# Graph softmax kept in PSUM: mask added by a TensorE product, two alternating score banks

**Profile.** One profiled execution on the slowest core, in us unless ns is written; L12 is line 12 of the kernel. 1 busy time (PEld: TensorE's weight loads), 2 busy tenths in 40 slices (PEclk: granted clock), 3 DMA queues, 4 the chain that ended last, 5 costly groups with the idle time before them and its releaser, 6 DMA issues.

```text
span 497.8 us, 18247 instructions; the slowest of 8 cores (489.8 to 497.8 us)
## 1 busy us (share of the span) xinstructions
PE 359.5 (72%) x8023; PEld 213.2 (43%) x8023; DVE 400.6 (80%) x895; ACT 304.5 (61%) x555; POOL 237.7 (48%) x201
## 2 busy tenths in 40 slices
PE   0310599878787776878996777787787777997996
PEld 0210567444343443433693434444444443344555
DVE  5898984899999999998406858899999993766674
ACT  2254443368788777778313468899998888213741
POOL 2091401367688555531004375689998864110410
PEclk9999979877788899789998757778877779999977
DMA  4200227100000000000229960000000000005020
GB/s 111 86 1 1 90 44 213 24 4 2 4 4 3 3 3 4 1 4 3 52 48 299 326 214 3 3 3 3 4 4 3 3 24 1 1 1 165 6 86 5
DMA packets 15439, 23.13 MB, mean 46 GB/s; under 512 B 4128, under 2 KB 7680, under 8 KB 15360
## 3 DMA queue, kind: packets, MB, share of 16 engines
q1 hardware_dynamic: 13552, 20.60, 14.2%
q10 hardware_dynamic: 1808, 1.36, 1.0%
HBM read 19.78 MB, written 0.08 MB: 40 GB/s over the span
## 4 chain that ended last, share of the span: by engine, by line
DVE 42%; PE 35%; issue 12%; ACT 8%; DMA 2%; POOL 1%; SPq 0%; ACTq 0%; DVEq 0%; POOLq 0%
DVE work L1616 8%; PE conv_ps L1054 5%; PE conv_ps L1061 5%; PE weighed_ps L973 5%; DVE work L1601 4%; DVE mx L1609 3%; ACT work L766 3%; PE weighed_ps L1038 2%; DVE work L1623 2%; PE turned_ps L1004 2%; DVE stats L1583 2%; DVE rs L1594 2%; PE scores_ps L1014 2%; PE conv_ps L962 2%; DVE w_qkv L1398 2%
## 5 line engine op out<-in xcount | busy, mean ns | idle before, releaser
L532 POOL TENSOR_TENSOR work<-work 128x480 f16<-128x480 f32 (+1 forms) x88 | 103.6, 1198 | 61.4 <-DVE work L1537 57.3
L1054 PE MATMUL conv_ps<-work,w_nb 128*128 128x480 f32 (+1 forms) x88 | 59.4, 764 | 62.7 <-ACT work L778 59.2
L766 ACT ACTIVATE work<-weighed_ps 64x480 f32<-64x480 f32 (+1 forms) x176 | 97.4, 553 | 2.9 <-PE weighed_ps L1038 1.4
L548 POOL TENSOR_TENSOR work<-work 128x512 f16<-128x512 f32 (+1 forms) x44 | 50.0, 1136 | 89.4 <-ACT work L730 89.4
L723 ACT ACTIVATE work<-work 128x480 f32<-128x480 f32 (+1 forms) x44 | 26.2, 596 | 55.6 <-DVE work L1616 55.6
L1616 DVE TENSOR_TENSOR work<-work,mx 128x480 f32<-128x480 f32 (+1 forms) x44 | 59.9, 1361 | 0.1
L1061 PE MATMUL conv_ps<-work,w_nb 128*128 128x480 f32 (+1 forms) x88 | 58.8, 757 | 0.0
L716 ACT ACTIVATE work<-turned_ps 128x1024 f16<-128x1024 f16 (+1 forms) x44 | 44.2, 1004 | 10.4 <-PE turned_ps L1004 9.5
L1601 DVE TENSOR_TENSOR work<-scores_ps,same_point 128x480 f32<-128x480 f32 (+1 forms) x44 | 28.0, 635 | 22.7 <-PE scores_ps L1014 22.7
L1612 DVE TENSOR_TENSOR work<-work,rr 128x480 f32<-128x480 f32 (+1 forms) x44 | 45.5, 1033 | 0.1
L1054 PEld LDWEIGHTS conv_ps<-work,w_nb 128*128 128x128 f32 x88 | 16.6, 232 | 67.3 <-issue 58.8
(11 more groups left out here) (277 smaller groups left out, 703.6 us busy)
## 6 DMA issues: line engine op xcount, KB each, us to landing
w_qkv<-w_q SPq DMA_DIRECT2D x2, 2048.0 KB, 19.1
marks_area<-w_o SPq DMA_DIRECT2D x2, 2048.0 KB, 24.4
work<-key_scratch SPq DMA_DIRECT2D x4, 512.0 KB, 4.8
work<-feats SPq DMA_DIRECT2D x32, 64.0 KB, 2.3
w_up_area<-w_a SPq DMA_DIRECT2D x1, 2048.0 KB, 9.2
w_qkv<-w_a SPq DMA_DIRECT2D x1, 2048.0 KB, 8.9
w_qkv<-w_k SPq DMA_DIRECT2D x1, 1024.0 KB, 6.3
w_qkv<-w_v SPq DMA_DIRECT2D x1, 1024.0 KB, 11.7
```

Source lines behind the costliest of these rows:

```text
L532: ins = pool.tensor_tensor(over(G["d"][:, slot, g, 32 * first:], [[32, n // GROUP], [K, GROUP], [1, K]]), over(G["sorted_t"][:, b, g, cols ...
L548: pool.tensor_tensor(G["a_lo"][:, 1 - par, blocks], G["et"][:, 1 - par, blocks], G["a_hi"][:, 1 - par, blocks], ALU.subtract).then_inc(wei ...
L766: ins = act.activation(over(G["u"][rows, par, q, :], [[ROWS, STRIPS], [ROWS * STRIPS, tiles(t)], [1, ROWS]]), over(weighed_ps[rows, 0, c0: ...
L1054: pe.matmul(to, w_nb[:, L, 0, :], G["u"][:, par, 0, 0:n * K], start=True, stop=False)
```

**Old kernel.**

| what | value |
|---|---|
| time, median of 3 runs (lowest, highest) | 500.88 us (500.32, 501.49) |
| span of the profiled execution, slowest core | 497.8 us |
| spans of the 8 cores | 489.8 to 497.8 us |
| PE, DVE, ACT, POOL busy | 359.5, 400.6, 304.5, 237.7 us |
| chain that ended last | DVE 42%, PE 35%, issue 12%, ACT 8% |
| one step of the first layer, mask addition to mask addition | 163.54 to 170.00 us |
| its ScalarE operations, us each | 0.61, 1.13, 0.63, 0.56, 1.13, 1.02 |
| the same step's TensorE, at the high clock | turns 0.62, scores 0.65, conv 1.04 and 0.37, weigh 0.68, conv 1.07 |
| TensorE at the low clock (309 to 315 us) | conv 1.94 and 0.61, weigh 0.99, conv 1.97, turns 0.91, scores 0.65 |

**Computes.**

```python
allf = jnp.stack(per_method, axis=-1)            # neighbour minus centre
allf = allf[..., perm]
x = allf.reshape(B * N, k, total)                # k = 10
x16 = x.astype(jnp.float16).astype(jnp.float32)
qh = x16.reshape(B * N, k, nheads, headdim)      # headdim = 64
scores = jnp.einsum('bihd,bjhd->bhij', qh, qh) / np.float32(np.sqrt(headdim))
attn = jax.nn.softmax(scores, axis=-1)
out = jnp.einsum('bhij,bjhd->bihd', attn, qh).reshape(B * N, k, total)
fused = out @ W_lin.T + b_lin
```

**Change tried.** The mask, as bf16, is written into a score bank by a product with the identity, and both heads' scores are added to it in that same bank; the banks alternate by step instead of by head. Maximum, subtraction, exponential, sum and multiplication work on the bank in PSUM, with the subtraction's result in SBUF for ScalarE, and the multiplication's in SBUF for the transposition. The subtraction now comes before the multiplication, and `maxima_out` before the transposition. `gram` waits for the multiplication of two steps before, the second head's products for the first's.

```diff
@@ -153,6 +154,7 @@
         ident = sb("ident", [P, P], F32)
         ident16 = sb("ident16", [P, P], F16)
         same_point = sb("same_point", [P, ROWS], F32)
+        mask16 = sb("mask16", [P, ROWS], BF16)
         tie_break = sb("tie_break", [P, P], F32)
         iota = sb("iota", [P, N], F16)
         ones = sb("ones", [P, 1], BF16)
@@ -217,6 +219,7 @@
         plan_graph = [("sorted_t", (B, PAIRS, S_WIDTH), F32), ("centre_t", (B, PAIRS, NPAD), F32),
                       ("d", (2, PAIRS, GROUPS * 32), F16), ("e", (2, TILES * HEADS, 32), F32),
                       ("u", (2, PAIRS, COLS), F32), ("dt", (3, TILES, PAIRS * P), F16),
+                      ("shifted", (TILES * HEADS, ROWS), F32),
                       ("et", (2, TILES * HEADS, 32), F32), ("a_hi", (2, TILES * HEADS, 32), F16),
                       ("a_lo", (2, TILES * HEADS, 32), F16), ("h", (COLS,), F32)]
@@ -307,7 +310,8 @@
         borders_set = sem("borders_set")
 
         differences_ready, scores_ready, differences_turned, turned_moved = (sem(n) for n in ("differences_ready", "scores_ready", "differences_turned", "turned_moved"))
-        scores_masked, maxima_ready, maxima_taken_off, exponentials_ready = (sem(n) for n in ("scores_masked", "maxima_ready", "maxima_taken_off", "exponentials_ready"))
+        maxima_ready, maxima_taken_off, exponentials_ready = (sem(n) for n in ("maxima_ready", "maxima_taken_off", "exponentials_ready"))
+        mask16_ready, first_heads_scored = sem("mask16_ready"), sem("first_heads_scored")
         sums_ready, reciprocals_ready, weights_ready, weights_turned_ready = (sem(n) for n in ("sums_ready", "reciprocals_ready", "weights_ready", "weights_turned_ready"))
         weights_high, weights_low = sem("weights_high"), sem("weights_low")
         weighed, weighed_moved, convolved, convolved_moved, convolved_used = (sem(n) for n in ("weighed", "weighed_moved", "convolved", "convolved_moved", "convolved_used"))
@@ -368,6 +372,10 @@
         def tiles(t):
 
             return -(-points(t) // (GROUP * STRIPS))
+
+
+        def block_scores(t, n):
+            return scores_ps[:, t % 2, 0:ROWS * n].rearrange("p (a c) -> p a c", c=ROWS)
 
 
         def place(t, b):
@@ -579,6 +587,8 @@
 
             act.wait_ge(ident_loaded, 16)
             act.activation(ident16[:], ident[:], ACT.Copy).then_inc(ident16_ready, 1)
+            act.wait_ge(constants_loaded, 16 * 3)
+            act.activation(mask16[:], same_point[:], ACT.Copy).then_inc(mask16_ready, 1)
 
 
             act.wait_ge(input_variance, B)
@@ -719,8 +729,8 @@
 
                 def exponentials(t):
                     act.wait_ge(maxima_taken_off, base + t + 1)
-                    e = G["e"][:, t % 2, 0:tiles(t) * HEADS, 0:ROWS]
-                    act.activation(e, e, ACT.Exp,
+                    n = tiles(t) * HEADS
+                    act.activation(block_scores(t, n), G["shifted"][:, 0:n], ACT.Exp,
                                    scale=1.0 / 8.0).then_inc(exponentials_ready, 1)
@@ -995,8 +1005,26 @@
                     pe.wait_ge(differences_ready, base + t + 1)
                     if t % STEPS == 0:
                         pe.wait_ge(first_points_ready, B * L + t // STEPS + 1)
+                    if base + t >= 2:
+                        pe.wait_ge(weights_ready, base + t - 1)
+                    pe.matmul(scores_ps[:, par, 0:GROUP_BLOCKS * ROWS], ident16[:], over(mask16[:], [[0, GROUP_BLOCKS], [1, ROWS]]),
+                              start=True, stop=False, skip_group_check=True)
+
+                    def head_scores(hh):
+                        for q in range(PAIRS):
+                            rows = slice(HEAD * hh, HEAD * (hh + 1))
+                            for tile in range(TILES):
+                                for g in range(STRIPS):
+                                    c0 = 32 * (STRIPS * tile + g)
+                                    o0 = ROWS * (HEADS * tile + 2 * q + hh)
+                                    ins = pe.matmul(scores_ps[32 * g:32 * g + 32, par, o0:o0 + ROWS],
+                                                    G["d"][rows, par, q, c0:c0 + 32], G["d"][rows, par, q, c0:c0 + ROWS],
+                                                    start=False, stop=True, tile_position=(HEAD * hh, 32 * g),
+                                                    skip_group_check=True)
+                        return ins
+
+                    head_scores(0).then_inc(first_heads_scored, 1)
                     if base + t >= 1:
-                        pe.wait_ge(scores_masked, base + t)
                         pe.wait_ge(turned_moved, base + t)
                     for tile in range(TILES):
                         for q in range(PAIRS):
@@ -1004,18 +1032,9 @@
                             ins = pe.transpose(turned_ps[:, 0, :].bitcast(F16)[:, o0:o0 + P],
                                                G["d"][:, par, q, P * tile:P * (tile + 1)], ident16[:])
                     ins.then_inc(differences_turned, 1)
-                    for hh in range(2):
-                        for q in range(PAIRS):
-                            rows = slice(HEAD * hh, HEAD * (hh + 1))
-                            for tile in range(TILES):
-                                for g in range(STRIPS):
-                                    c0 = 32 * (STRIPS * tile + g)
-                                    o0 = ROWS * (PAIRS * tile + q)
-                                    ins = pe.matmul(scores_ps[32 * g:32 * g + 32, hh, o0:o0 + ROWS],
-                                                    G["d"][rows, par, q, c0:c0 + 32], G["d"][rows, par, q, c0:c0 + ROWS],
-                                                    start=True, stop=True, tile_position=(HEAD * hh, 32 * g),
-                                                    skip_group_check=True)
-                    ins.then_inc(scores_ready, 1)
+
+                    pe.wait_ge(first_heads_scored, base + t + 1)
+                    head_scores(1).then_inc(scores_ready, 1)
 
 
                 def weigh(t, par):
@@ -1063,7 +1082,7 @@
 
 
                 def third_conv(half):
-                    pe.wait_ge(scores_masked, 2 * ALL_STEPS)
+                    pe.wait_ge(weights_ready, 2 * ALL_STEPS)
                     cols = slice(512 * half, 512 * (half + 1))
                     for b in range(B):
                         for n, f in enumerate((feats0, feats1)):
@@ -1107,6 +1126,7 @@
 
                 pe.wait_ge(centres_ready, B * (L + 1))
                 pe.wait_ge(centre_weights_ready, 1)
+                pe.wait_ge(mask16_ready, 1)
                 if L:
                     pe.wait_ge(convolved_moved, ALL_STEPS)
                 dense(bank[2], WARM_UP_LAYER[L][0])
@@ -1585,43 +1605,41 @@
                 def softmax(t):
 
                     now, before = t < ALL_STEPS, 1 <= t <= ALL_STEPS
-                    blocks, blocks_b = (slice(0, tiles(i) * HEADS if 0 <= i < ALL_STEPS else 0) for i in (t, t - 1))
-                    n, n_b = blocks.stop, blocks_b.stop
-                    e, e_b = G["e"][:, t % 2, blocks, 0:ROWS], G["e"][:, (t - 1) % 2, blocks_b, 0:ROWS]
+                    n, n_b = (tiles(i) * HEADS if 0 <= i < ALL_STEPS else 0 for i in (t, t - 1))
+                    blocks, blocks_b = slice(0, n), slice(0, n_b)
+                    a_b = G["e"][:, (t - 1) % 2, blocks_b, 0:ROWS]
                     if before:
 
                         dve.wait_ge(exponentials_ready, base + t)
-                        dve.tensor_reduce(rs[:, (t - 1) % 2, blocks_b], e_b, AX.X, ALU.add).then_inc(sums_ready, 1)
+                        dve.tensor_reduce(rs[:, (t - 1) % 2, blocks_b], block_scores(t - 1, n_b), AX.X, ALU.add).then_inc(sums_ready, 1)
                     if now:
 
                         dve.wait_ge(scores_ready, base + t + 1)
-                        if base + t >= 2:
-                            dve.wait_ge(weights_turned_ready, base + t - 1)
-                        pairs = n // 2
-                        dve.tensor_tensor(over(e, [[32, 2], [64, pairs], [1, ROWS]]),
-                                          over(scores_ps[:, 0, :], [[512, 2], [ROWS, pairs], [1, ROWS]]),
-                                          over(same_point[:], [[0, 2], [0, pairs], [1, ROWS]]), ALU.add).then_inc(scores_masked, 1)
+                        dve.tensor_reduce(mx[:, t % 2, blocks], block_scores(t, n), AX.X, ALU.max).then_inc(maxima_ready, 1)
                     if before:
                         dve.wait_ge(sums_ready, base + t)
                         dve.reciprocal(rr[:, (t - 1) % 2, blocks_b], rs[:, (t - 1) % 2, blocks_b]).then_inc(reciprocals_ready, 1)
                     if now:
-                        dve.wait_ge(scores_masked, base + t + 1)
-                        dve.tensor_reduce(mx[:, t % 2, blocks], e, AX.X, ALU.max).then_inc(maxima_ready, 1)
+                        dve.wait_ge(maxima_ready, base + t + 1)
```

(32 more changed lines are left out.)

**Estimate beforehand.** The prediction took VectorE to bound the first layer and ScalarE nearly the second; about 19 us (22 x 0.85) and about 3 us (22 x 0.15) made 22 us, 500.9 to 479, range 467 to 492 in 8 of 10 cases.

**Effect.** Faster: a run takes 8.5% less time than it did.

| | before | after |
|---|---|---|
| time, median (lowest, highest) | 501.19 us (500.32, 501.92), 4 runs | 458.34 us (458.18, 458.51), 4 runs |
| ratio, 95% interval | | 0.915 (0.9125 to 0.9175) |
| span of the profiled execution | 497.8 us | 456.6 us |
| DVE, ACT, POOL busy | 400.6, 304.5, 237.7 us | 337.1, 300.7, 215.6 us |

The change is 42.9 us faster. The forecast was 479 us, 467 to 492: a gain of 22 us, so the direction was right and the size about half of what came.

A forecast was written before the change was run, and what follows sets the result against it.

The forecast's parts named there:

- The three operations shed 1.76 us of VectorE's step: Graph stage: mask addition gone, 0.635 us a step; subtraction and multiplication 0.73 and 0.40 us less with a PSUM source.
- ScalarE then limits, at 5.6 us a step of the first layer: First layer: step falls from 6.46 to 5.6 us, ScalarE's six operations lasting 5.1; 22 x 0.85, about 19 us gained.
- The second layer has little room behind ScalarE, 3 us: Second layer: ScalarE nearly full, 19.20 us of 20 in 340 to 360 us; gain 22 x 0.15, about 3 us.
- TensorE's idle stretches before the convolution shorten, and the granted clock holds better: TensorE before the convolution: idle stretches up to 3.6 us shorten, so the clock should hold better; no separate gain given.
- The counter case: Graph stage: TensorE sets the pace at the low clock in most steps, 44 x 0.1 us more, 505 us; slower 0.08.

**Why the forecast had the mechanism and half of the size.**

**The main cause.** Some 35 of the 43 us, by two runs, are time in which VectorE was held up by GpSimd. Its subtraction and multiplication read both sources from SBUF and took 1.41 and 1.04 us on average beside GpSimd's operations; with a source in PSUM they take 0.61 and 0.65. With GpSimd's operations of the step cut to a sixteenth in the old kernel, and nothing of VectorE changed, they fell to 0.66 and 0.69 us and the kernel from 500 to 465.5 us. That run frees GpSimd as well, which gave about 3 us between the layers. But with GpSimd's full work the changed kernel with the mask on VectorE took 465.1 us. The other 7 us are the mask addition, gone from VectorE: put back, in PSUM, it made 465.1 us of 458.3. The Trainium skill, "SBUF — State Buffer", section "SBUF: two separate sides", says that the two engines share one pair of ports as an exclusive lock, which a VectorE operation with two SBUF inputs needs against a GpSimd operation that reads SBUF. The traces agree: in the old kernel a subtraction that began during GpSimd's difference ended 0.52 us after that did, and lasted 1.47 us.

**The three operations shed 1.76 us of VectorE's step: right for the three.** By the pages' means of all shapes they shed 0.635 + (1.361 - 0.603) + (1.033 - 0.636) = 1.79 us. The price was that of the mask addition, which also reads PSUM and, as the forecast noted, isn't slowed when GpSimd runs beside it. VectorE's busy time in the first layer fell by less, 32 us in 22 steps or 1.45 a step. Part of the difference is a new stall, which the forecast didn't consider: VectorE's comparisons of marks (128 x 1024 f16, SBUF to SBUF), 0.46 us each at most times, now take up to 1.42 in the first layer, where they fall together with GpSimd's copies of weights:

```profile
126.78 1.42 DVE L1534 TENSOR_SCALAR marks_area<-iota,rank_by_layer 128x1024 f16<-128x1024 f16 x1
```

```profile
126.69 1.23 POOL L518 TENSOR_TENSOR w_up_area<-w_up_area 128x512 bf16<-128x512 f32 x1
```

**ScalarE then limits, at 5.6 us a step of the first layer: the limit right, the step mis-sized.** The forecast added up the durations of ScalarE's six operations, 5.1 us, and expected 5.6, with no number for the 0.5 on top. The step is 4.85 us from exponential to exponential (5.38 where one more copy of weights falls into it), 4.96 on average. The extra 0.5 didn't come: ScalarE was busy for 97.9 of the layer's 104 us. And in three places of the step an operation begins about 0.09 us before the end of the one before it, so that the sum of durations was too long. The first layer gave 29 us instead of 19 on one core (133 to 104 us), and 26 on the mean of the eight.

**The second layer has little room behind ScalarE, 3 us: wrong, the largest miss in proportion.** It gave 13 us (137 to 124, and 13 on the mean of the eight cores). The forecast read one window of 20 us, in which ScalarE was busy 19.2, as if it were the layer. Over the whole layer ScalarE was busy 113 us of 137 and VectorE 121. The mean step was 6.5 us, with single ones of 7.6 to 7.9 and one near 10. After the change the last thirteen full steps are 5.9 on every core, ScalarE's own length with two copies of weights. On the mean of the eight cores 9 of the 13 us come from the steps behind the first seven and 4 from the first seven, beside whose first steps weights are loaded (DMA share 0.99 to 1.00 for 20 us in the old kernel). What limits those seven was not tried. So the gain that the forecast lacked lies in these two terms: 7 to 10 us in the first layer and 10 in the second.

**TensorE's idle stretches before the convolution shorten, and the granted clock holds better: right.** In the first layer it rose from 0.83 to 1.00 of the full 2.4 GHz, in the second from 0.80 to 0.91. The waits before the convolution, between 120 and 220 us up to 3.6 us long in the old kernel, are 1.2 us there at most. After one such wait of 3.25 us in the old kernel's second layer TensorE ran at 1.2 GHz, and a pair of products with float weights took 1.97 us; at 2.4 GHz it takes 1.07. What the clock alone gave was not tried; in the first layer it should be little, as VectorE was busy for 128 of the old 133 us.

**The counter case, that TensorE sets the pace because the bank is kept until the multiplication and the second head's products wait for the first's: didn't come.** The forecast put it at 505 us; the time fell to 458.3. VectorE waits for the scores 38 us in all, but in most steps ScalarE is full meanwhile. No wait between the heads shows in this step of the changed kernel: the second head's products (L1020, from 154.87) follow the transposes (L1032) at once. The idle 0.54 us lies inside them, with nothing in the profile that ended it.

```profile
154.01 0.37 PE L1020 MATMUL scores_ps<-work 64*32 64x30 f16 x32
154.32 0.62 PE L1032 MATMUL turned_ps<-ident,work 128*128 128x128 f16 x8
154.87 0.24 PE L1020 MATMUL scores_ps<-work 64*32 64x30 f16 x10
155.65 0.32 PE L1020 MATMUL scores_ps<-work 64*32 64x30 f16 x22 [0.54 <-issue]
```

What the alternating banks gave by themselves was not tried alone, and it is little: with the old banks and order, the mask left out and the subtraction out of PSUM the old kernel took 463.0 us. The 4.7 us from there to 458.3 also hold the multiplication, which was still held up in part (0.89 us instead of 0.65).

**What the forecast didn't consider: the order.** In the old kernel the new order alone gave 13 us (500.0 to 486.9 us): it moved the subtraction to where GpSimd held it up less, 0.86 us instead of 1.41, while the multiplication went from 1.04 to 1.40, and a step of the first layer from 6.46 to 6.03 us. The changed kernel with softmax back in SBUF, but with its order, its banks and TensorE's mask, took 484.9 us, with the same steps of 6.03 us. In the changed kernel, where neither is held up, the old order made 458.9 us of 458.3. So the order matters while the two operations can be held up, and no longer once they can't. These parts can't be added: what the order gives is a part of the stalls.

**What to carry to other kernels.**

If an operation of VectorE takes twice as long as another of the same size, look for what GpSimd does at that moment before calling it slow; a source left in PSUM took it out of GpSimd's way here, and GpSimd gained too. Then look whether another operation of VectorE has moved into GpSimd's way. When the limit moves to another engine, take that engine's step from start to start over the whole stage, not from a sum of durations or from its busiest window.

**What the runs showed of the hardware.**

- Being held up depends on where GpSimd stands when the operation comes: the same float subtraction of 128 x 480 took 0.65, 1.18, 1.48 or 1.61 us in the old kernel's trace, and 0.65 wherever GpSimd was idle. GpSimd pays as well: its differences took 1.21 us on average in the old kernel, as this line shows, and 1.03 in the changed one:

```profile
L532 POOL TENSOR_TENSOR work<-work 128x480 f16<-128x480 f32 x84 | 100.0, 1210 | 4.1 <-PE scores_ps L1014 4.1
```

- An operation of VectorE with one large source in SBUF can be held up too: six of the changed kernel's comparisons of marks, f16 to f16, took 1.03 to 1.42 us beside a GpSimd copy and each ended 0.27 to 0.29 us after it; with GpSimd idle they took 0.46.
- The Trainium skill, "VectorE: DVE Perf Modes", section "Rules for kernel authors", offers for work on a product's output either to accept the single rate out of PSUM or to copy it to SBUF first where many operations follow. Here, with float data and a busy GpSimd, the copy was the dear way: 484.9 us with it, in the changed kernel, and 458.3 us with four operations that read the bank in place and an exponential that writes it.
